# Moving the takeover of attention outputs on VectorE, and one panel split to GpSimd, in a macaron block on eight cores

## What was changed

The change has two parts. `o_high(0)`, `o_low(0)` and `o_low(1)` leave the ends of rounds 0 and 1 on VectorE and are issued in the next round, behind the four biases of that round and ahead of `pt_low(i, 2)`. The second half of the third group's output weights, panel `("o", 2, 1)`, is split by GpSimd instead of VectorE; GpSimd has the first half already.

```diff
 LOW_ON_DVE = ({("gu", c) for c in range(1, 5)} | {("gu", 2 * p + 1) for p in WINO} | {("d", n) for n in range(NPAIR)} |
               {("q", g, n) for g in range(3) for n in range(2)} | {("v", 0), ("k", 0)} |
-              {("o", g, 1) for g in range(2, NG - 2)} |
+              {("o", g, 1) for g in range(3, NG - 2)} |
               {("gu2", s, 1) for s in range(3, NPAIR)} | {("d2", s) for s in range(2, NPAIR)})
@@
                     second_values_low(range(2, 3))
                 if i == NG - 2:
                     scale_probs(NG - 1, QT - 2, QT - 1, 2)
+                if i == 1:
+                    o_high(0)
+                if 0 < i <= MIXED_GROUPS - 2:
+                    o_low(i - 1)
                 pt_low(i, 2)
                 if i < NG - 2:
                     scale_probs(i + 1)
@@
                     for panel in panels:
                         if panel != ("d2", 2):
                             low(panel)
-                if i == 0:
-                    o_high(0)
-                if i + 2 < MIXED_GROUPS:
-                    o_low(i)
```

## The program it belongs to

```python
x = x + 0.5 * ffn(layernorm(x))     # RMS norm, silu(x gate^T) * (x up^T), down^T; inner size 1792
x = x + attn(layernorm(x))
x = x + 0.5 * ffn(layernorm(x))

# attn: 32 query heads, 8 key/value heads, head size 128, causal, bias -slope * sqrt(distance)
qkv = hidden_states @ w_qkv
scores = einsum('bqhgd,bkhd->bhgqk', q, k) * scale
attn = softmax(scores + bias, axis=-1)
out = einsum('bhgqk,bkhd->bqhgd', attn, v).reshape(B, S, NH * D)
return out @ w_o
```

## Where the time went without the edit

| | before |
|---|---|
| time, median of 3 runs | 294.01 us (293.99 to 294.81) |
| time of the profiled execution | 294.13 us |
| span of the profiled core (core 4) | 292.3 us |
| spans of the eight cores | 291.0 to 292.3 us |
| mean granted clock of TensorE | 0.999 to 1.000 |
| TensorE busy | 286.0 us (98%) |
| VectorE busy | 206.3 us (71%) |
| ScalarE busy | 188.6 us (65%) |
| GpSimd busy | 125.5 us (43%) |
| TensorE's share of the chain that ended last | 92% |

### One profiled run, no edit

One profiled execution on the slowest core, in us unless ns is written; L12 is line 12 of the kernel. 1 busy time (PEld: TensorE's weight loads), 2 busy tenths in 40 slices (PEclk: granted clock), 3 DMA queues, 4 the chain that ended last, 5 costly groups with the idle time before them and its releaser, 6 DMA issues.

```text
span 292.3 us, 4667 instructions; the slowest of 8 cores (291.0 to 292.3 us)
## 1 busy us (share of the span) xinstructions
PE 286.0 (98%) x1710; PEld 252.7 (86%) x1710; DVE 206.3 (71%) x387; ACT 188.6 (65%) x376; POOL 125.5 (43%) x74
## 2 busy tenths in 40 slices
PE   7899999999999999999999999999999999999996
PEld 7798889998989898878998888978989898878885
DVE  3789999497887998886897626384546548367663
ACT  2466747464654876278777878667866758685741
POOL 3500044042333300750033998957956474479400
PEclk9999999999999999999999999999999999999999
DMA  6972443314141444334042667583747456258811
GB/s 147 299 260 109 151 140 113 118 54 128 44 140 70 144 135 155 84 131 147 0 136 85 209 179 212 189 234 129 221 140 215 145 149 212 74 152 234 279 53 38
DMA packets 12407, 42.78 MB, mean 146 GB/s; under 512 B 1376, under 2 KB 1632, under 8 KB 12384
## 3 DMA queue, kind: packets, MB, share of 16 engines
q1 hardware_dynamic: 12384, 42.47, 47.1%
HBM read 42.21 MB, written 0.26 MB: 145 GB/s over the span
## 4 chain that ended last, share of the span: by engine, by line
PE 92%; DVE 3%; DMA 2%; ACT 1%; issue 1%; SPq 0%
PE bank L1472 16%; PE bank L1474 16%; PE bank L1473 16%; PE bank L1574 6%; PE bank L1575 6%; PE bank L1576 6%; PE bank L1804 3%; PE bank L1809 3%; PE bank L1805 3%; PE bank L1762 2%; DMA raw<-w_gu_dram 2%; PE bank L1529 2%; PE bank L1668 1%; PE bank L1784 1%; PE bank L1792 1%; PE bank L1700 1%
## 5 line engine op out<-in xcount | busy, mean ns | idle before, releaser
L525 POOL TENSOR_TENSOR c_lo<-raw,c_hi 128x1024 fp32r<-128x1024 f32 x4 | 11.5, 2882 | 48.5 <-ACT c_hi L630 48.5
L525 POOL TENSOR_TENSOR wq_lo<-raw,wq_hi 128x1024 fp32r<-128x1024 f32 x10 | 24.2, 2434 | 14.4 <-ACT wq_hi L630 14.4
L1472 PE MATMUL bank<-d_hi,h_hi 128*128 128x512 f32 (+1 forms) x72 | 28.4, 394 | 0.0
L1473 PE MATMUL bank<-d_lo,h_hi 128*128 128x512 f32 (+1 forms) x72 | 27.7, 385 | 0.0
L1474 PE MATMUL bank<-d_hi,h_lo 128*128 128x512 f32 (+1 forms) x72 | 27.6, 384 | 0.0
L808 ACT ACTIVATE scores<-scores,neg_max 128x512 f32<-128x512 f32 (+3 forms) x32 | 17.8, 559 | 7.1 <-DVE neg_max L1251 7.1
L1270 DVE TENSOR_TENSOR pt_lo<-bank,pt_hi 128x512 fp32r<-128x512 f32 (+2 forms) x24 | 13.2, 553 | 11.2 <-ACT pt_hi L817 11.1
L525 POOL TENSOR_TENSOR gu_lo<-raw,gu_hi 128x1024 fp32r<-128x1024 f32 x6 | 16.8, 2817 | 7.5 <-ACT gu_hi L630 7.5
L525 POOL TENSOR_TENSOR wo_lo<-raw,wo_hi 128x1024 fp32r<-128x1024 f32 x8 | 19.2, 2408 | 0.5 <-ACT wo_hi L630 0.5
L1276 DVE TENSOR_TENSOR o_lo<-bank,o_hi 128x512 fp32r<-128x512 f32 x8 | 5.5, 692 | 18.2 <-ACT o_hi L822 18.1
L1251 DVE CUSTOM_DVE_ANT_0 scores<-bank,dist 128x512 f32<-128x512 f32 (+3 forms) x32 | 14.3, 485 | 3.7 <-PE bank L1474 3.7
(11 more groups left out here) (302 smaller groups left out, 1049.0 us busy)
## 6 DMA issues: line engine op xcount, KB each, us to landing
raw<-w_gu_dram SPq DMA_DIRECT2D x23, 512.0 KB, 4.4
raw<-w_q_dram SPq DMA_DIRECT2D x16, 512.0 KB, 4.4
raw<-w_o_dram SPq DMA_DIRECT2D x16, 512.0 KB, 4.4
raw<-w_d_dram SPq DMA_DIRECT2D x14, 512.0 KB, 4.4
raw<-w_v_dram SPq DMA_DIRECT2D x4, 512.0 KB, 3.6
raw<-w_k_dram SPq DMA_DIRECT2D x4, 512.0 KB, 4.4
x_others<-x_dram SPq DMA_DIRECT2D x3, 256.0 KB, 7.4
raw<-w_gu_dram SPq DMA_DIRECT2D x2, 256.0 KB, 5.6
```

What stands on the lines that cost most here:

```text
L525: pool.tensor_tensor(lo, raw[w % RING][:, :], f(hi), ALU.subtract).then_inc(low_pool_done, 1)
L1472: pe.matmul(dst, w_hi, m_hi, start=first, stop=False)
L1473: pe.matmul(dst, w_hi, m_lo, start=False, stop=False)
```

## Forecast, written ahead of the run

TensorE, busy 98% of the span at full granted clock, was taken to bound the kernel, so only its idle time could be won. All three score-bank waits go: 294.0 - 1.4 = 292.6 us, range 292.1 to 293.5 us.

## Timing with the edit

Faster: a run takes 0.81% less time than it did.

| | before | after |
|---|---|---|
| time, median of 6 runs | 294.05 us (293.99 to 294.81) | 291.82 us (291.65 to 292.27) |
| ratio | | 0.9919 (95%: 0.9905 to 0.9933) |
| time and span of the profiled execution | 294.13, 292.3 us | 291.66, 289.9 us |
| spans of the eight cores | 291.0 to 292.3 us | 289.5 to 289.9 us |
| TensorE busy | 286.0 us | 285.7 us |

The change saves 2.23 us, and 1.97 to 2.79 us by the interval of the ratio. I had forecast 1.4 us.

What follows compares the result with a forecast made beforehand.

Steps and rivals of the forecast that it cites:

- TensorE's waits for the score banks are what can be won, and that they all go: Attention's rounds 1 to 3: TensorE idles for score banks VectorE's first bias frees; all three waits go, 1.4 us in all.
- the takeover fits behind the biases: Ends of rounds 0 and 1: the takeover of the outputs, moved, fits the 1.26 us VectorE waits for ScalarE.
- The size of the sum: TensorE's three waits for a score bank, 1.4 us together, all go: 294.0 - 1.4 = 292.6 us.
- the panel split pays 0.8 us of the gain by leaving VectorE: Round 3: without the 3.30 us split, VectorE's first bias begins near 191.6 us, not 192.65; the longest wait, 0.8 us, goes.
- the added work on GpSimd costs nothing: GpSimd gets one more split, about 2.4 us; its next panel would end near 196.5 us, before the query split at 199.17.
- The strongest way to the other side: GpSimd frees raw buffers 1.5 us later, delaying a load; TensorE waits about 1.5 us: 294.1 us; no separate chance given.
- gain return at the joint to the last stage: At the joint to the last stage some of the gain may be lost again, giving 293.2 us; no separate chance given.

## Afterwards

### Why the prediction was right in kind and too small in size

**The main cause.** The kernel is faster because TensorE no longer waits, in attention's rounds 1, 2 and 3, for VectorE to free the two score banks. The stretch from the seven transposes to the query products took 1.68, 1.76 and 2.20 us on the profiled core and takes 1.26 us in each round after: 0.42 + 0.50 + 0.94 = 1.86 us of the 2.23 us measured. On the mean of the eight cores all of attention fell from 130.0 to 128.2 us, by the same 1.8 us. With the takeover of the outputs moved alone all three stretches were 1.26 us as well, and the kernel took 291.91 us, against 291.82 us with both parts; with the panel split moved alone only round 3's was, and it took 292.90 us.

**That TensorE's waits for the score banks are what can be won, and that they all go: right.** The listed waits of 1.4 us in three places are gone, and the three stretches are as long as round 0's, which waits for nothing.

**That the takeover fits behind the biases: right.** In round 2 the low part of the outputs left 0.67 us of the 1.26 us for which VectorE had waited for ScalarE. In round 1 the high part moves as well, and the two left none of it; the next row on VectorE began 0.03 us after ScalarE was done.

**The size of the sum: wrong, and the step that failed.** The sum took the listed idle time, 0.28 + 0.35 + 0.79 = 1.42 us, for the cost. But each of the three places held a second, shorter wait that no list showed: the last score tile needs the other bank, which VectorE's second bias frees. From the first score product behind the wait to the first query product round 1 took 163.01 - 162.29 = 0.72 us, and with no wait, in round 3 after, it takes 191.74 - 191.16 = 0.58 us. With the second bias cut from 384 to 128 columns and the first as late as before, rounds 1 and 2 came down by 0.12 and 0.13 us. So the term was 1.86 us, not 1.4 us; that alone gives 294.01 - 1.86 = 292.15 us, at the very edge of the range of 292.1 to 293.5 us, so that the time fell out of it only with the rest.

**The rest, some 0.4 us, lies in the slowest core and not in the mean; why is not shown.** The measured gain is 2.23 us, and at least 1.97 us by its interval. The time is that of the slowest core. Over the 35 executions of the kernel before that are on record the mean span of a core is 291.5 us, and over the six after it is 289.7 us: 1.8 us, which the stretches make up. The slowest core stood 0.7 us above that mean before and 0.4 us after, in the mean of the executions; in the six other kernels it was 0.5 to 1.0 us. In the two profiles this is the start-up: the slowest core of the kernel before was at its first query transposes at 128.0 us, and the other seven at 126.7 to 127.3 us; after, the eight are there at 127.0 to 127.5 us. Nothing in the change touches the start-up, and its mean over the cores is 127.1 us before and 127.2 us after. So the rest looks like the spread of executions, but that it is chance was not shown. With the takeover moved alone, the same 1.86 us in the stretches came with a ratio of 0.9934 (0.9922 to 0.9946), which 1.86 us in 294 us (0.9937) fits.

**That the panel split pays 0.8 us of the gain by leaving VectorE: half right.** The prediction read VectorE's 3.30 us as what this split takes. Undisturbed it takes 1.22 us. The 3.30 us were 2.2 us of being shut out by GpSimd, whose own split of another panel had begun 0.18 us earlier and ended at 191.64 us, and 1.1 us behind it. With nothing but a wait added to GpSimd, so that VectorE went first, the split took 1.22 us in its old place and round 3 had no wait. With the takeover moved alone, VectorE and GpSimd changed order by themselves, and with a copy of 0.69 us on VectorE ahead of them they changed back: the split took 3.05 us and the stretch 2.51 to 2.57 us. The order changed as GpSimd gained less than VectorE did: on core 0, counted from the first transpose of round 1, VectorE's split began after 28.17 us before and after 27.22 us with the takeover moved, and GpSimd's after 27.93 and 27.35 us. So the panel's move added nothing measurable to the takeover's in round 3 (291.82 against 291.91 us); what it does is to take VectorE's split, and with it this race, out of round 3. The two parts overlap: either one alone takes the whole wait out of round 3.

The Trainium skill, on its page "SBUF — State Buffer" in the section "🔬 SBUF: two separate sides", says that VectorE and GpSimd share one pair of ports as an exclusive lock, that an operation of VectorE with two SBUF inputs needs it against one of GpSimd that reads SBUF, and that whoever starts first has it for the whole instruction. The traces here agree, to both sides: 3.02 to 3.41 us in place of 1.22 us on VectorE where GpSimd was first, and 3.38 to 3.41 us in place of 2.4 us on GpSimd where VectorE was. The 3.30 us in the rows ahead of the prediction were a sign of this that I passed over.

**That the added work on GpSimd costs nothing: right.** With seven eighths of that split left out on top of the change the kernel took 292.05 us, no less than the 291.82 us with it, and the mean span was 289.7 us in both. Its next panel was done at 195.2 us, ahead of the query split at 197.3 us. The strongest way to the other side, a wait of 1.5 us from later raw buffers, did not come. Nor did gain return at the joint to the last stage: from the transposes there to the end of the span the cores took 34.2 to 34.9 us before and 34.2 to 34.6 us after.

### What to carry to other kernels

- What a wait costs is the length of the stretch with it less the length of the same stretch where nothing holds it up (here round 0 of the same loop), not the idle time listed: shorter waits behind it can be missing from the list. Here it was 1.86 us against 1.42 us.
- Where a VectorE row reads from SBUF and is much longer than the same shape elsewhere, look at what GpSimd was doing when it began, before its work is moved: here it took 3.02 to 3.41 us where it began 0.09 to 0.50 us behind GpSimd's, and 1.25 to 1.43 us where it began 0.13 to 0.31 us ahead. Where such an operation stands in front of what the critical engine waits for, order the two engines or put both operations on one.
- Two parts of a change can act on the same wait and then don't add up; measure each alone before crediting one.

### What the runs showed of the hardware that I had not expected

The same exclusion seems to show on work that nobody waits for, the four scalings of the probabilities, SBUF to SBUF with one tensor input; no run here took it apart. On the profiled cores they take 1.27 us in rounds 1 and 2 before, and 3.49 and 3.47 us after. The change is not what does it. In both kernels and on every core GpSimd begins a panel split 0.99 to 1.01 us after the first of the four, just as the last one begins, and either engine can be the one held. On cores 2 and 3 of the kernel before VectorE is held in both rounds too; after, it is held on all eight cores in round 1 and on four in round 2. Where it is held, the last scaling takes about 2.5 us and GpSimd's split 2.39 to 2.41 us; where it is not, the four take 1.27 to 1.28 us and GpSimd's split 2.52 to 2.54 us. VectorE in round 1 after, with the two splits of GpSimd that begin in it:

```profile
164.79 0.69 DVE L1127 CAST o_hi<-bank 128x512 fp32r<-128x512 f32 x1
165.51 0.69 DVE L1276 TENSOR_TENSOR o_lo<-bank,o_hi 128x512 fp32r<-128x512 f32 x1
166.14 0.42 DVE L1270 TENSOR_TENSOR pt_lo<-bank,pt_hi 128x256 fp32r<-128x256 f32 x1
166.48 0.17 DVE L1259 RECIPROCAL row_inv<-row_sum 128x4 f32<-128x4 f32 x1
166.68 3.49 DVE L1263 TENSOR_SCALAR scores<-scores,row_inv 128x512 f32<-128x512 f32 x4
167.69 4.77 POOL L525 TENSOR_TENSOR wq_lo<-raw,wq_hi 128x1024 fp32r<-128x1024 f32 x2 [0.80 <-ACT wq_hi L630]
170.09 0.68 DVE L1225 SCALAR_TENSOR_TENSOR k_lo<-bank,k_hi 128x512 fp32r<-128x512 f32 x1
```

This used up the 1.44 us that VectorE had idled ahead of this low key part, and cost no time: from the transposes of round 1 to those of round 2 TensorE took 13.41 us after and 13.84 us before on these cores, less by the 0.42 us of the stretch. Operations that read a PSUM bank were not held: the first bias keeps its 0.68 to 0.69 us while GpSimd's split runs (190.15 us in the kernel after).
